# Pair loop of a decoder block on eight Trainium2 cores: sums copied ahead of the slot's exponential, last reciprocals behind short maxima, value products first, an output product two slots on

## The chip, the cores and the metric

The kernel runs as one program on all 8 NeuronCores of one Trainium2 chip. Every core works on its own half of one of four batch rows (512 of 1,024 positions). Each core has TensorE (PE in the profile, matrix products into the eight PSUM banks), VectorE (DVE), ScalarE (ACT), GpSimdE (POOL), SyncE (SP, here the issuer of the transfers) and 16 DMA engines. The metric is the device time in microseconds of the slowest core.

## The reference

One pre-norm decoder layer on `x` of 4 x 1024 x 512, in float32: a linear attention, a causal cross attention with 16 heads of 32, and a linear layer with a low-rank addition.

```python
x = x + attn(layernorm(x), Wq, Wk, Wv, Wo, bo)
x = x + xattn(layernorm(x), ctx, ctx, wq, wk, wv, wo, 1)
x = x + ffn(layernorm(x), kernel, bias, a, b)
...
def xattn(q, k, v, wq, wk, wv, wo, autoregressive_mask):
    qp = (q @ wq.T).reshape(-1, H, S, HD)
    kp = (k @ wk.T).reshape(-1, H, S, HD)
    vp = (v @ wv.T).reshape(-1, H, S, HD)
    scores = jnp.einsum('bhqd,bhkd->bhqk', qp, kp) * scale
    scores = jnp.where(causal, scores, -1e9)
    attn = jax.nn.softmax(scores, axis=-1)
    out = jnp.einsum('bhqk,bhkd->bhqd', attn, vp).reshape(-1, S, E)
    return out @ wo.T
```

The reshape makes "heads" out of consecutive rows, so a head's 1,024 queries are 64 rows of `x`, each cut into 16 pieces of 32.

## The kernel before

Up to about 165 us of the span the kernel does the linear attention, the projections of the cross attention and the weights of the last layer. The change lies behind that, in the **pair loop**: four pairs (0 to 3) of two heads each. A head (`hd` 0 or 1) has `U` = 8 units, so a pair has `NU` = 16 units k. For every unit there are, in order:

- a **first score product** (`first_pass`, L1494 on PE) with its mask (L1500), whose row maxima VectorE takes (L785, `mx`). Its width grows with k inside a head: 128, 256, up to 1,024 columns.
- a **second score product** (`second_pass`, L1520, mask L1526) with the maxima taken off, whose exponential ScalarE writes to SBUF (L1128, `pt`). Its width falls with k: 1,024 down to 128.
- additions of the exponentials into `total` by GpSimdE, for all but the last pair (L525 for the first two units of a head, L532 for the next six).
- a **value product** (`values`, L1545) into the accumulator `av`.

When a head's eight units are done, `sums` (L1565) multiplies `total` by ones into `den`, which lies in the same PSUM bank as `av`. ScalarE copies that bank to SBUF (`values_out`, L1175, `avd`). VectorE takes four **reciprocals** of the sums (`invert`, L795, one for each chunk c of 0 to 3) and multiplies (`normalize`, L800). ScalarE and VectorE split the result into a high and a low part (`high` L1163, `low` L844), and TensorE multiplies it with the output weights (`output`, four chunks c of three products, L31 to L33). VectorE adds this to the rows (L848), takes the statistics (`last_stats`, L557 to L562); GpSimdE takes the root (L449) and ScalarE normalizes, for the last linear layer (`feed`).

All engines run the same hand-written software pipeline by **slots**. `turn(p, more)` covers slots 10 to 25; slot s does the second product of unit s and the first product of the same unit one pair later, and the value products of two earlier units in every odd slot (`value_units`, L1529): slot 17 does units 14 and 15, slot 19 the first two of the next head. A turn therefore holds two **half-turns**, slots 10 to 17 and 18 to 25, and each begins with the `sums` of a finished head, at slot U+2 = 10 or NU+2 = 18. Numbered through, half-turns 1 and 2 belong to pair 0, 3 and 4 to pair 1, 5 and 6 to pair 2, 7 and 8 to pair 3. An engine executes its list in order, so an instruction that waits holds all that stands behind it. The waits that matter are in `second_pass` (L1503), `values` (L1533), `sums` (L1556) and `maxima` (L1569), all of TensorE; `t_exp` counts exponentials, `g_max` maxima, `o_out` copies by `values_out`, `s_add` GpSimdE's additions:

```python
def second_pass(p, k):
    ...
    pe.wait_ge(t_exp, n - 1)
    ...
    if k % U in (0, 1):
        pe.wait_ge(g_max, min(n + (NU - 1), PAIRS * NU))
...
def values(p, k):
    ...
    pe.wait_ge(t_exp, p * NU + (k + 1))
    ...
    if k % U == 0:
        pe.wait_ge(o_out, 2 * p + hd)
...
def sums(p, hd):
    ...
        pe.wait_ge(s_add, (2 * p + (hd + 1)) * (U - 2))
```

So the second product of units 16 and 17 waits for VectorE's maxima up to the 896- and the 1,024-column one, the first value product of a head for ScalarE's copy of the head before, and the sums for GpSimdE. The transposed maxima of pair 2's second head wait for an addition of VectorE to the rows (`y_done`). The maxima go on as bias rows: transposed (L1579), split by ScalarE (L1140) and VectorE (`nm_low`, L790), and sent through DRAM by SP into the operand of the second product. In the turn of pair 1 and later, `last_stats` adds one root per pair to GpSimdE's list, ahead of its first addition of the following pair (L542). For pair 3 VectorE adds the totals itself (L828, L839), and the last head's sums are made by TensorE beside the value products (L1551).

Of the kernel before, what the change touches and what calls it, by code (L numbers as in the profile page):

```python
# [20 lines left out]
C = D // P  # L21
# [21 lines left out]
def decoder(nc, x, cxT, Wq, Wk, WvT, Wo, bo, wqT, wkT, wvT, woT, w, bias, aT, b, ident_in, masks_in, out):  # L43
# [12 lines left out]
    U = R // 8  # L56
# [28 lines left out]
    with ctx:  # L85
# [469 lines left out]
        def _(v):  # L555
# [313 lines left out]
            def turn(p, more):  # L869
                for slot in range(FIRST, FIRST + NU):  # L870
# [9 lines left out]
                    if U + 3 <= slot < U + 3 + C and more > 0:  # L880
                        invert(p, 0, slot - (U + 3))
                    if slot == NU and more > 0:
                        normalize(p, 0)
                        if p > 0:
                            output(p - 1)
                    if slot == NU + 1 and more > 0 and p > 0:
                        last_stats(p - 1)
                    if slot == NU + 2 and more >= 1:
                        nm_low(p + 1, 1)
                        if more == 1:  # L890
                            first_sum(p + 1, 0)
                        low(p, 0)
                    if slot == NU + 3 and more > 0 and p > 0:
                        last_shift(p - 1)
                    if NU + 3 <= slot < NU + 3 + C and more > 0:
                        invert(p, 1, slot - (NU + 3))
                    if slot == NU + U and more > 0:
                        normalize(p, 1)
                        if p > 0:
                            turn_low(T + TQ + p - 1)  # L900
                    if slot == NU + U + 1 and more == 1:
                        last_residual(0)
# [46 lines left out]
        def _(act):  # L949
# [235 lines left out]
            def turn(p, more):  # L1185
                for slot in range(FIRST, FIRST + NU):
                    if slot // NU <= more:
                        unit(p + slot // NU, slot % NU)
                    if slot in (U + 2, NU + 2):
                        values_out(p, slot // U - 1)  # L1190
# [8 lines left out]
                    if slot == NU + 1 and more >= 1:  # L1199
                        high(p, 0)  # L1200
                        maxima(p + 1, 1)
# [63 lines left out]
        def _(pe):  # L1265
# [341 lines left out]
            def turn(p, more):  # L1607
                for slot in range(FIRST, FIRST + NU):
                    if slot == U + 2 or slot == NU + 2 and more > 0:
                        sums(p, slot // U - 1)  # L1610
                    if slot // NU <= more:
# [6 lines left out]
                    for n in value_units(slot):  # L1618
                        if n // NU <= more:
                            values(p + n // NU, n % NU)  # L1620
# [10 lines left out]
                    if slot == NU + 1 and more >= 1:  # L1631
# [3 lines left out]
                    if slot == NU + U + 1 and more == 1:  # L1635
                        output(p, 0)
                    if slot in (U + 2, U + 3) and more == 0:
                        for c in ((1, 2), (3,))[slot - (U + 2)]:
# [82 lines left out]
```

## Time and profile before

| | us |
|---|---|
| median of 3 runs | 279.35 (279.15 to 295.07) |
| the profiled execution | 279.54 |
| its span on the slowest core (core 2) | 277.7 |
| spans of the other cores | 274.7 to 276.9 |
| PE / DVE / ACT / POOL busy on core 2 | 252.8 / 162.8 / 139.6 / 121.0 |

The span runs from the first to the last instruction of a core; 1.84 us of the execution's time lie around it. Durations are those of the profiler; ends of matrix products are modelled, and the next one may start before the printed end of the one before it. "[0.72 <-ACT avd L1175]" says that the engine stood idle for 0.72 us before the instruction and that ScalarE's write of `avd` ended it. PEclk is the granted share of TensorE's clock: 1.00 is 2.4 GHz, 0.50 is 1.2 GHz.

### The profile page before, as it was taken

To read this page: it belongs to the slowest core of one execution; us is meant where nothing else is said; L and a number is where in the kernel's file an instruction comes from. 1 tells how busy PE (TensorE), PEld (TensorE's weight loads), DVE (VectorE), ACT (ScalarE), POOL (GpSimd) and SP (SyncE) were. 2 spreads that over 40 slices of the span, in tenths; PEclk is the share of its full clock that TensorE was granted. 3 is DMA by queue.
4 is the path that set the end of the run, shared out by engine and by line. 5 is a ranking of instruction groups with operands and counts; after the bars stand their busy time and mean duration, and the time that the engine had idled before them with its cause. 6 is when DMAs were issued, how large, how long until landed. Compare 5 with 4: busy or idle time off the path is not lost.

```text
span 277.7 us, 4774 instructions; the slowest of 8 cores (274.7 to 277.7 us)
## 1 busy us (share of the span) xinstructions
PE 252.8 (91%) x1828; PEld 189.7 (68%) x1828; DVE 162.8 (59%) x308; ACT 139.6 (50%) x227; POOL 121.0 (44%) x96
## 2 busy tenths in 40 slices
PE   1999989989999999999999789898798989969995
PEld 1777868868888757879877566555565656646774
DVE  2379954542336533471558735487777968872763
ACT  3579975074111811124063853697857865872310
POOL 2566765067300240014207128779784886300220
PEclk9999999999999999999999958999999999997999
DMA  6999800505410343204969355952520000010012
GB/s 157 314 308 221 269 19 2 151 15 136 97 56 0 101 126 115 76 0 153 220 148 221 65 147 118 153 117 59 99 40 3 2 4 4 4 41 0 2 38 78
DMA packets 36471, 26.93 MB, mean 97 GB/s; under 512 B 12096, under 2 KB 28096, under 8 KB 36448
## 3 DMA queue, kind: packets, MB, share of 16 engines
q1 hardware_dynamic: 35584, 26.22, 37.1%
q10 hardware_dynamic: 864, 0.39, 0.8%
q8 instruction: 15, 0.25, 0.4%
q14 instruction: 8, 0.07, 0.1%
HBM read 19.99 MB, written 5.83 MB: 93 GB/s over the span
## 4 chain that ended last, share of the span: by engine, by line
PE 59%; DVE 16%; issue 9%; ACT 6%; POOL 5%; DMA 2%; SPq 1%; ACTq 0%; DVEq 0%; POOLq 0%
PE psum L31 12%; PE psum L33 11%; PE psum L32 11%; DVE mx L785 7%; PE psum L1520 6%; PE psum L1545 5%; PE psum L1494 4%; PE psum L39 3%; DMA raw<-in_L_attn_Wo_dram 2%; PE psum L1276 2%; DVE avd L795 2%; PE psum L1416 2%; PE psum L1565 1%; POOL wk_lo L462 1%; PE psum L1500 1%
## 5 line engine op out<-in xcount | busy, mean ns | idle before, releaser
L785 DVE TENSOR_REDUCE mx<-psum 128x1 f32<-128x128 f32 (+3 forms) x64 | 47.0, 746 | 26.6 <-PE psum L1500 26.2
L1128 ACT ACTIVATE pt<-psum 128x1024 f32<-128x1024 f32 (+3 forms) x64 | 41.4, 653 | 33.9 <-PE psum L1526 33.6
L532 POOL TENSOR_TENSOR total<-total,pt 128x768 f32<-128x768 f32 (+5 forms) x36 | 41.9, 1165 | 6.5 <-ACT pt L1128 1.9
L1520 PE MATMUL psum<-qs,kg 98*128 98x512 f32 (+4 forms) x96 | 33.7, 412 | 3.6 <-DVE mx L785 3.5
L449 POOL TENSOR_TENSOR rstd<-mv,power 128x1 f32<-128x1 f32 x16 | 9.5, 594 | 58.0 <-DVE mv L562 58.0
L1494 PE MATMUL psum<-ks,qg 96*128 96x384 f32 (+4 forms) x96 | 29.1, 359 | 1.6 <-DVE mx L785 1.6
L1545 PE MATMUL psum<-pt,vt 128*32 128x32 f32 (+7 forms) x512 | 23.8, 299 | 3.9 <-ACT avd L1175 3.9
L1520 PEld LDWEIGHTS psum<-qs,kg 98*128 98x128 f32 x96 | 17.2, 204 | 12.3 <-issue 9.3
L1494 PEld LDWEIGHTS psum<-ks,qg 96*128 96x128 f32 x96 | 17.5, 199 | 3.3 <-DVE mx L785 2.2
L525 POOL TENSOR_TENSOR total<-pt 128x896 f32<-128x896 f32 x6 | 12.5, 2092 | 15.6 <-ACT pt L1128 15.6
L1545 PEld LDWEIGHTS psum<-pt,vt 128*32 128x32 f32 x512 | 12.6, 110 | 8.1 <-ACT pt L1128 4.1
L795 DVE RECIPROCAL avd<-avd 128x64 f32<-128x64 f32 x28 | 14.7, 534 | 4.2 <-ACT avd L1175 4.2
L1148 ACT ACTIVATE kg<-ks 96x512 fp32r<-96x512 f32 x16 | 16.9, 1082 | 0.0
L1500 PE MATMUL psum<-mask,identb 128*128 128x64 bf16 (+1 forms) x96 | 15.4, 215 | 0.0
L1526 PE MATMUL psum<-mask,identb 128*128 128x64 bf16 (+1 forms) x96 | 14.7, 210 | 0.0
L1500 PEld LDWEIGHTS psum<-mask,identb 128*128 128x128 bf16 x96 | 7.1, 102 | 10.8 <-issue 8.5
L1062 ACT ACTIVATE hT_hi<-psum 128x512 fp32r<-128x512 f32 x8 | 4.7, 598 | 18.7 <-PE psum L39 18.7
L31 PE MATMUL psum<-hT_hi,wk_hi 128*128 128x512 f32 x32 | 12.9, 402 | 0.9 <-DVE wk_lo L649 0.9
L31 PE MATMUL psum<-hT_hi,hn_hi 128*128 128x512 f32 x32 | 13.0, 408 | 0.1
L702 DVE TENSOR_TENSOR hT_lo<-psum,hT_hi 128x512 fp32r<-128x512 f32 x8 | 5.5, 691 | 12.6 <-ACT hT_hi L1062 12.5
L470 POOL TENSOR_TENSOR wk_lo<-raw,wk_hi 128x2048 fp32r<-128x2048 f32 x2 | 9.2, 4615 | 8.3 <-ACT wk_hi L1104 6.6
L33 PE MATMUL psum<-hT_hi,hn_lo 128*128 128x512 f32 x32 | 12.6, 392 | 0.0
(177 smaller groups left out, 653.1 us busy)
## 6 DMA issues: line engine op xcount, KB each, us to landing
ks<-qk SPq DMA_DIRECT2D x12, 256.0 KB, 6.7
qs<-qk SPq DMA_DIRECT2D x9, 256.0 KB, 4.6
raw<-in_L_attn_Wv_dram SPq DMA_DIRECT2D x4, 256.0 KB, 6.0
raw<-in_L_attn_Wo_dram SPq DMA_DIRECT2D x4, 256.0 KB, 6.5
xt<-in_x_dram SPq DMA_DIRECT2D x4, 256.0 KB, 7.6
ek<-in_L_attn_Wq_dram SPq DMA_DIRECT2D x1, 1024.0 KB, 10.4
xo<-in_x_dram SPq DMA_DIRECT2D x4, 256.0 KB, 11.7
ek<-in_L_attn_Wk_dram SPq DMA_DIRECT2D x1, 1024.0 KB, 15.5
```

The costliest lines, as they stand in the source:

```text
L31: pe.matmul(out, lh, rh, start=first, stop=False)
L32: pe.matmul(out, lh, rl, start=False, stop=False)
L33: return pe.matmul(out, ll, rh, start=False, stop=last)
L532: pool.tensor_tensor(out_, out_, probs(k), ALU.add).then_inc(s_add, 1)
L785: v.tensor_reduce(mx[:, k:k + 1], scores(k), mybir.AxisListType.XY, ALU.max, negate=True).then_inc(g_max, 1)
L795: v.reciprocal(o[hd][:, c, :], o[hd][:, c, :]).then_inc(rec_done, 1)
L1128: act.activation(probs(k), shifted(k), ACT.Exp, scale=SCALE).then_inc(t_exp, 1)
L1148: act.activation(out_, in_.bitcast(F32), ACT.Copy).then_inc(done, 1)
L1494: pe.matmul(out_[:, cs, :], qg[0:K, k, :], ks[p][0:K, cs, R * hd:R * hd + w_], start=True, stop=False)
L1500: last = pe.matmul(out_[:, cs, w_ - 8:w_], identb[:, :], mask[0][:, cs, :], start=False, stop=True)
L1520: pe.matmul(out_[:, cs, :], kg[0:K + 2, k, :], qs[p][0:K + 2, cs, R * hd + at:R * (hd + 1)], start=True, stop=False)
L1545: last = pe.matmul(av[HD * q:HD * (q + 1), :, at:R], vt[p][:, k, :], rhs[:, :, q, :], start=(at == 0), stop=(k % U == U - 1), skip_group_c ...
```

## The change

The edits lie all inside the pair loop; no instruction is added or dropped.

- ScalarE: `values_out` stands ahead of the slot's exponential in slots 10 and 18, no longer behind it.
- TensorE: in slots 17 and 25 of a turn (those with `slot % U == 1`) the value products stand ahead of the slot's score products.
- VectorE: the last reciprocal of a head (c = 3) moves from slot 14 or 22, ahead of the 1,024-column maxima, to slot 16 or 24, behind the next head's 128-column maxima and right ahead of `normalize`. In slot 24 `turn_low` moves ahead of both.
- All engines, pairs 1 and on: the transposed maxima of the second head (`maxima(p + 1, 1)`) are made in slot 18, not 17; on TensorE they now stand behind the sums, on ScalarE behind the copy and the exponential, and VectorE's part (`nm_low`) goes from slot 18 to 19.
- TensorE, last pair: the output product of pair 2 starts in slot 10 of pair 3's turn, behind the sums and the score product, with two chunks there and two in slot 11; before, its chunk 0 stood in slot 25 of the turn before.

```diff
@@ -877,27 +877,32 @@
                         if more >= 1:
                             nm_low(p + 1, 0)
                         low(p - 1, 1)
-                    if U + 3 <= slot < U + 3 + C and more > 0:
+                    if U + 3 <= slot < U + 3 + C - 1 and more > 0:
                         invert(p, 0, slot - (U + 3))
                     if slot == NU and more > 0:
+                        invert(p, 0, C - 1)
                         normalize(p, 0)
                         if p > 0:
                             output(p - 1)
                     if slot == NU + 1 and more > 0 and p > 0:
                         last_stats(p - 1)
                     if slot == NU + 2 and more >= 1:
-                        nm_low(p + 1, 1)
+                        if p == 0:
+                            nm_low(p + 1, 1)
                         if more == 1:
                             first_sum(p + 1, 0)
                         low(p, 0)
+                    if slot == NU + 3 and more >= 1 and p > 0:
+                        nm_low(p + 1, 1)
                     if slot == NU + 3 and more > 0 and p > 0:
                         last_shift(p - 1)
-                    if NU + 3 <= slot < NU + 3 + C and more > 0:
+                    if NU + 3 <= slot < NU + 3 + C - 1 and more > 0:
                         invert(p, 1, slot - (NU + 3))
                     if slot == NU + U and more > 0:
-                        normalize(p, 1)
                         if p > 0:
                             turn_low(T + TQ + p - 1)
+                        invert(p, 1, C - 1)
+                        normalize(p, 1)
                     if slot == NU + U + 1 and more == 1:
                         last_residual(0)
                     if more == 0:
@@ -1184,10 +1189,10 @@
 
             def turn(p, more):
                 for slot in range(FIRST, FIRST + NU):
+                    if slot in (U + 2, NU + 2):
+                        values_out(p, slot // U - 1)
                     if slot // NU <= more:
                         unit(p + slot // NU, slot % NU)
-                    if slot in (U + 2, NU + 2):
-                        values_out(p, slot // U - 1)
                     if slot == U + 4 and more >= 1:
                         gather_k(p + 1, 0, 0)
                     if slot == U + 5 and more >= 2:
@@ -1198,6 +1203,7 @@
                         gather_k(p + 1, 0, 1)
                     if slot == NU + 1 and more >= 1:
                         high(p, 0)
+                    if slot == NU + (1 if p == 0 else 2) and more >= 1:
                         maxima(p + 1, 1)
                     if slot == NU + 3 and more >= 1 and p > 0:
                         last_norm(p - 1)
@@ -1608,6 +1614,10 @@
                 for slot in range(FIRST, FIRST + NU):
                     if slot == U + 2 or slot == NU + 2 and more > 0:
                         sums(p, slot // U - 1)
+                    if slot % U == 1:
+                        for n in value_units(slot):
+                            if n // NU <= more:
+                                values(p + n // NU, n % NU)
                     if slot // NU <= more:
                         second_pass(p + slot // NU, slot % NU)
                     if slot // NU + 1 <= more:
@@ -1615,9 +1625,10 @@
                         first_mask(slot % NU)
                     if slot // NU <= more:
                         second_mask(slot % NU)
-                    for n in value_units(slot):
-                        if n // NU <= more:
-                            values(p + n // NU, n % NU)
+                    if slot % U != 1:
+                        for n in value_units(slot):
+                            if n // NU <= more:
+                                values(p + n // NU, n % NU)
                     if slot == NU + 5 and 0 < p < PAIRS - 1:
                         pe.wait_ge(nm_lo, 2 * p + 4)
                         if more == 1:
@@ -1628,14 +1639,12 @@
                     if slot == NU + 2 and more == 0:
                         turn_rows(T + TQ + PAIRS - 2)
                         feed(1, (0, 1))
-                    if slot == NU + 1 and more >= 1:
+                    if slot == NU + (1 if p == 0 else 2) and more >= 1:
                         maxima(p + 1, 1)
                     if 0 < p < PAIRS - 1 and U + 4 <= slot < U + 4 + C:
                         output(p - 1, slot - (U + 4))
-                    if slot == NU + U + 1 and more == 1:
-                        output(p, 0)
                     if slot in (U + 2, U + 3) and more == 0:
-                        for c in ((1, 2), (3,))[slot - (U + 2)]:
+                        for c in ((0, 1), (2, 3))[slot - (U + 2)]:
                             output(p - 1, c)
                     if slot == NU + U and more == 0:
                         for c in range(C):
```

TensorE's list at the end of half-turn 3 (slots 17 and 18 of pair 1), before; `pt,vt` are value products, `qs,kg` and `ks,qg` second and first score products, `ident,mx` the transposed maxima, `total,ones` the sums:

```order
L1520 MATMUL psum<-qs,kg 128x8x56 x2
L1494 MATMUL psum<-ks,qg 128x16x16
L1500 MATMUL psum<-mask,identb 128x16x8
L1526 MATMUL psum<-mask,identb 128x8x8 x2
L1545 MATMUL psum<-pt,vt 32x4x16 x4
L1545 MATMUL psum<-pt,vt 32x4x8 x4
L1579 MATMUL psum<-ident,mx 8x128
L1565 MATMUL psum<-total,ones 32x256 x4
L1520 MATMUL psum<-qs,kg 128x8x48 x2
```

And after the change (its lines are those of the changed file):

```order
L1551 MATMUL psum<-pt,vt 32x4x16 x4
L1551 MATMUL psum<-pt,vt 32x4x8 x4
L1526 MATMUL psum<-qs,kg 128x8x56 x2
L1500 MATMUL psum<-ks,qg 128x16x16
L1506 MATMUL psum<-mask,identb 128x16x8
L1532 MATMUL psum<-mask,identb 128x8x8 x2
L1571 MATMUL psum<-total,ones 32x256 x4
L1526 MATMUL psum<-qs,kg 128x8x48 x2
L1500 MATMUL psum<-ks,qg 128x16x24
L1506 MATMUL psum<-mask,identb 128x16x8
L1532 MATMUL psum<-mask,identb 128x8x8 x2
L1585 MATMUL psum<-ident,mx 8x128
```

The value products of units 14 and 15 went ahead of the score products of slot 17, and the transposed maxima behind those of slot 18.

VectorE's list at the end of half-turn 1 (slots 14 to 18 of pair 0), before:

```order
L785 TENSOR_REDUCE mx<-psum 128x1
L795 RECIPROCAL avd<-avd 128x64
L785 TENSOR_REDUCE mx<-psum 128x1 x2
L800 TENSOR_TENSOR avd<-avd 128x256
L785 TENSOR_REDUCE mx<-psum 128x1 x2
```

And after:

```order
L785 TENSOR_REDUCE mx<-psum 128x1 x3
L795 RECIPROCAL avd<-avd 128x64
L800 TENSOR_TENSOR avd<-avd 128x256
L785 TENSOR_REDUCE mx<-psum 128x1 x2
L790 TENSOR_TENSOR nmt<-psum,nmt 8x128
```

The reciprocal went behind the 1,024- and the 128-column maxima.

TensorE's list where pair 3's turn begins (from the end of slot 25 to slot 11), before; `wxo,oT` are output products, `pt,ones` the last head's own sums:

```order
L1545 MATMUL psum<-pt,vt 32x4x8 x4
L31 MATMUL psum<-wxo_hi,oT_hi 128x512
L32 MATMUL psum<-wxo_lo,oT_hi 128x512
L33 MATMUL psum<-wxo_hi,oT_lo 128x512
L1565 MATMUL psum<-total,ones 32x256 x4
L1520 MATMUL psum<-qs,kg 128x8x48 x2
L1526 MATMUL psum<-mask,identb 128x8x8 x2
L31 MATMUL psum<-wxo_hi,oT_hi 128x512
L32 MATMUL psum<-wxo_lo,oT_hi 128x512
L33 MATMUL psum<-wxo_hi,oT_lo 128x512
```

And after:

```order
L1532 MATMUL psum<-mask,identb 128x8x8 x2
L1571 MATMUL psum<-total,ones 32x256 x4
L1526 MATMUL psum<-qs,kg 128x8x48 x2
L1532 MATMUL psum<-mask,identb 128x8x8 x2
L31 MATMUL psum<-wxo_hi,oT_hi 128x512
L32 MATMUL psum<-wxo_lo,oT_hi 128x512
L33 MATMUL psum<-wxo_hi,oT_lo 128x512
```

The first chunk of the output product went behind the sums and the second score product of slot 10.

## Rows read from the trace of the kernel before

**Rows 1.** Stretches: length, busy PE, PEld, DVE, ACT, POOL; PEclk, DMA share, GB/s.

```profile
175.44:186.78 11.34, 9.94 (x123) 6.55 (x122) 7.99 (x14) 8.43 (x15) 9.25 (x7) 1.00 0.74 129
186.78:198.12 11.34, 9.94 (x122) 6.55 (x121) 8.53 (x15) 8.73 (x16) 9.25 (x7) 1.00 0.50 95
198.12:211.77 13.65, 12.63 (x135) 8.77 (x134) 9.53 (x17) 9.07 (x16) 9.00 (x7) 1.00 0.14 23
211.77:223.85 12.08, 10.42 (x127) 7.00 (x126) 11.50 (x21) 9.98 (x19) 9.52 (x8) 1.00 0.02 3
223.85:236.82 12.97, 12.23 (x131) 8.27 (x130) 9.19 (x17) 7.14 (x15) 9.00 (x7) 1.00 0.02 3
236.82:249.71 12.89, 10.23 (x113) 6.68 (x113) 10.26 (x21) 9.95 (x19) 3.15 (x3) 1.00 0.08 24
249.71:257.74 8.03, 8.03 (x61) 5.13 (x61) 1.79 (x4) 2.00 (x3) 0.00 (x0) 0.79 0.00 1
...
250.92:254.33 3.41, 3.41 (x17) 2.28 (x10) 0.46 (x1) 1.30 (x2) 0.00 (x0) 0.50 0.00 0
```

**Rows 2.** Waits from 175 to 250 us: total, times, longest.

```profile
PE psum L1545 <- ACT avd L1175: 3.9, 6, 0.7
```

**Rows 3.** Timeline of ScalarE where half-turn 2 begins: start, duration, instruction.

```profile
188.31 0.81 ACT L1128 ACTIVATE pt<-psum 128x768 f32<-128x768 f32 x1 [0.56 <-PE psum L1526]
189.01 0.59 ACT L1175 ACTIVATE avd<-psum 128x512 f32<-128x512 f32 x1
```

**Rows 4.** Timeline of TensorE around the same place.

```profile
185.44 0.64 PE L1520 MATMUL psum<-qs,kg 98*128 98x448 f32 x2 [0.63 <-DVE mx L785]
...
186.26 0.38 PE L1545 MATMUL psum<-pt,vt 128*32 128x64 f32 x16
...
186.78 0.64 PE L1565 MATMUL psum<-total,ones 128*32 128x256 f32 x8
...
189.75 1.02 PE L1545 MATMUL psum<-pt,vt 128*32 128x256 f32 x16 [0.72 <-ACT avd L1175]
```

**Rows 5.** The chain of waits through half-turn 2: start, length, what.

```profile
195.02 0.54 DVE avd L795
195.56 1.09 DVE mx L785
...
196.78 0.65 PE psum L1520 x2
```

**Rows 6.** Timeline of GpSimdE in half-turns 1, 2 and 4.

```profile
178.27 7.87 POOL L532 TENSOR_TENSOR total<-total,pt 128x768 f32<-128x768 f32 x6
187.37 2.09 POOL L525 TENSOR_TENSOR total<-pt 128x896 f32<-128x896 f32 x1 [1.23 <-ACT pt L1128]
...
212.84 0.55 POOL L449 TENSOR_TENSOR rstd<-mv,power 128x1 f32<-128x1 f32 x1 [3.84 <-DVE mv L562]
213.35 2.09 POOL L525 TENSOR_TENSOR total<-pt 128x896 f32<-128x896 f32 x1
215.59 7.64 POOL L532 TENSOR_TENSOR total<-total,pt 128x768 f32<-128x768 f32 x6
```

**Rows 7.** Timeline of VectorE in half-turns 4 and 5.

```profile
213.91 1.81 DVE L844 TENSOR_TENSOR oT_lo<-avd,oT_hi 128x256 fp32r<-128x256 f32 x1
...
225.99 0.40 DVE L844 TENSOR_TENSOR oT_lo<-avd,oT_hi 128x256 fp32r<-128x256 f32 x1
```

**Rows 8.** Timeline of TensorE at the end of half-turn 3.

```profile
211.57 0.27 PE L1579 MATMUL psum<-ident,mx 128*8 128x128 f32 x1 [0.30 <-DVE xt L848]
```

**Rows 9.** Timeline of TensorE in half-turn 6 and where pair 3's turn begins.

```profile
237.92 0.48 PE L31 MATMUL psum<-wk_hi,hT_hi 128*128 128x512 f32 x1
...
249.71 0.50 PE L31 MATMUL psum<-wxo_hi,oT_hi 128*128 128x512 f32 x1 [2.33 <-DVE oT_lo L844]
```

**Rows 10.** The same view as rows 1 for core 6, early in half-turn 1.

```profile
170.33:177.10 6.77, 6.24 (x37) 3.52 (x38) 1.78 (x4) 2.00 (x3) 5.06 (x4) 0.50 0.70 105
```

**Rows 11.** Core 6: timeline of TensorE where that stretch begins.

```profile
170.74 1.08 PE L1565 MATMUL psum<-total,ones 128*32 128x256 f32 x8 [1.23 <-issue]
```

## Prediction

> **What bounds the kernel now.** The busy shares tell little: TensorE is busy for 91% of the span and yet waits at the same places again and again. I read first the stretches from sums to sums, to see how long a half-turn is and which engine is full in it [rows 1]; then who waited for whom [rows 2]; then the timelines of one half-turn [rows 3 to 6].
>
> Half-turns 1 and 2 take 11.34 us each, with TensorE busy for 9.94 and GpSimdE for 9.25 [rows 1]. Three waits stand in such a period. (a) Sums start at 186.78 and end near 187.4 [rows 4], but ScalarE first does the slot's exponential from 188.31 and copies the sums only from 189.01 [rows 3]; the value products then start at 189.75, after TensorE stood for 0.72 us [rows 4]. This wait adds up to 3.9 us over six half-turns [rows 2]. (b) VectorE goes through maxima with a reciprocal behind each; the last reciprocal starts at 195.02 and holds the widest maxima until 195.5 [rows 5]. (c) The second product of unit 17 (and of 25) waits 0.63 us for those maxima, and the value products, which need nothing of them, stand behind it [rows 4].
>
> Half-turns 3 and 5 are another stage: TensorE is busy for 12.63 of 13.65 and 12.23 of 12.97 us [rows 1], since pair p-1's output product lies there. At pair 3's start TensorE waits 2.33 us for VectorE's low part [rows 9], and right after that its clock falls to 0.50 for 3.41 us [rows 1].
>
> **The change part by part.** Times are of the slowest core's trace; "-x" says by how much an event comes earlier.
>
> *Copy ahead of the exponential.* The sums end at 187.4, the copy takes 0.59 [rows 3, 4], so it would be done by 188.05, before the exponential can start at 188.31. The exponential loses nothing, and the first value product finds its copy: -0.72, plus the 0.07 of handing over, so -0.79 where TensorE sets the pace. If ScalarE comes late (half-turns 4 and 6, where the two wide exponentials come late), the exponential is held by at most the copy's 0.6. The score product that needs its bank stands behind the value products, which end near 190.75, 1.6 us behind that exponential's end [rows 3, 4], so I count it at nothing; without that slack it would be 0.6 in each of the two.
>
> *Value products first.* They need exponentials 14 and 15, for which the second product of slot 17 waits too, so no wait is added. Their 0.32 us (186.26 to the transposes at 186.58, 0.2 before the sums) fill the 0.63 of wait (c): -0.32 in half-turns 1, 2 and 4. In 3 and 5 nothing waits there and they only change places.
>
> *Last reciprocal later.* It takes 0.45 out of the maxima's chain [rows 5]; behind the 128-column maxima it delays `normalize`, which ScalarE needs only behind the exponentials of the next two units. So -0.45 in half-turns 1, 2 and 4. In half-turn 3 it delays the rows' statistics by the same 0.45, and that is paid below.
>
> The three together would bring a period of 11.34 down to 9.8. **GpSimdE does not allow that.** From the second unit's exponential on it adds for 2.09 + 0.15 + 7.87, some 10.1 us, here from 187.37 to 197.5 [rows 6]; the six additions I take from half-turn 1, the 0.15 from the gap ahead of 215.59. The sums wait for its last addition. So, half-turn by half-turn:
>
> - Half-turn 1: GpSimdE ends at 178.27 + 7.87 = 186.14 whatever the others do, as its start lies before the change. The sums move from 186.78 only to 186.24: -0.54; TensorE, 0.79 + 0.45 + 0.32, would be there at 185.3.
> - Half-turn 2: GpSimdE goes on at 186.25, not 187.37, and ends at 196.36. Sums at 196.4 for 198.12: -1.7 (TensorE alone: 196.1).
> - Half-turn 3, full TensorE: -0.79 for the copy. The transposed maxima, which waited 0.30 for VectorE's addition and took 0.2 [rows 8], now stand behind the sums: -0.5. Sums at 208.7 for 211.77: -3.0.
> - Half-turn 4: GpSimdE starts behind the root at 212.84, which waited for VectorE's statistics [rows 6]. These come 2.5 earlier by TensorE and 0.45 later by the moved reciprocal, so about -2.05. Additions from 211.3, 2.09 + 0.15 + 7.64 long: end at 221.2. Sums at 221.3 for 223.85: -2.5. Half a microsecond is given back, and TensorE, which is through at about 219.1 (208.7 + 12.08, less the three edits' 1.56), stands for 2.2 us.
> - Half-turn 5, full TensorE: -0.79, and 0.2 of transposes behind the sums: -3.5 at 236.82.
> - Half-turn 6: the copy's wait was only 0.33 here (3.9 less five times 0.72), of which the transposes take 0.2. ScalarE's exponentials then lead to the low part as before: the output product may start at 246.1 for 249.71, -3.6.
> - Pair 3's start: 8.03 us at a mean clock of 0.79 is 6.3 us of work at full rate [rows 1]. Sums, score product and mask are 1.1 of it (236.82 to 237.92 in half-turn 6 [rows 1, 9]) and now run inside the wait for the low part, whose 2.3 us shrink to about 1. What follows the wait is 5.2 us: -2.8, if the clock holds (1.1 moved, 1.7 of half clock gone). Sum: -6.4.
>
> Behind it nothing is touched, so the rest moves along: 279.54 - 6.4 = 273.1.
>
> *The transposed maxima a slot later* leave the DMA chain 0.5 to 1 us less slack; it starts at `nm_low` and is wanted six slots later, some 6 us; I count nothing. Bounds: 0, and 1 us if the rows come late in half-turn 6, where the slack shrinks most.
>
> *What the trace has no row for: the clock with the new waits.* Two cases of this trace set the bounds. The 0.72 us waits leave PEclk at 1.00 [rows 1]; the 2.33 us wait is followed by 0.50 [rows 1, 9], and on core 6 one of 1.23 us as well [rows 10, 11]. The new 2.2 us in half-turn 4 is as long as the one that is mended. A fall of 3.41 us costs up to 1.7 us where TensorE sets the pace, as in half-turn 5 behind it, and nothing where it waits anyway. I take 1.5, near the upper end, and one such fall: the low clock moves from pair 3's start to half-turn 5 (or stays, with the 1 us left there). 273.1 + 1.5 = 274.6; the median of the runs stood 0.19 under the profiled execution, so **274.4**.
>
> **The rivals.**
>
> 1. *No wait is long enough, so no fall.* VectorE's low part took 0.40 in half-turn 5 and 1.81 in half-turn 4, where it began inside GpSimdE's first addition (213.35 to 215.44) and ended 0.28 behind it [rows 6, 7]. The Trainium skill (SBUF — State Buffer, section on the two separate sides) states that the ports which the two engines share are an exclusive lock for a whole instruction; the trace agrees, with 1.81 against 0.40. After the change the two come within 0.2 us of each other. If VectorE is late, its chain loses 1.4 or more, TensorE reaches the sums of half-turn 4 at about 220.7, waits only 0.6 there, and GpSimdE's end is unchanged. Then 273.1 less 0.19 = 272.9. For it speaks the near tie, against it that VectorE comes first in my count.
> 2. *Two falls*, one behind half-turn 4 and one at pair 3's start, whose remaining wait of 1.0 us lies between 0.72 and 1.23: 275.9.
> 3. *The copy brings nothing in the full half-turns.* If it is late on ScalarE, half-turns 3 and 5 keep their 0.72: 274.4 + 1.6 = 276.0. Against it stands the free ScalarE between 187.5 and 188.3 [rows 3].
> 4. *Slower than before.* TensorE's new wait for GpSimdE in every half-turn (0.9 in the first by the count above, 0.3 in the second, more where GpSimdE is held by the lock) drops the clock again and again. Five falls at 1.5 instead of one that cost 1.7 before: 273.1 + 7.5 = 280.6, so 280.4. It decides from the point where waits near 0.9 bring a fall; the 0.72 waits stand against it.
>
> **How the numbers follow.** The forecast, one fall, has 0.47; no fall 0.28; two falls 0.13; no gain by the copy 0.07; slower 0.05. The low end lies 0.7 under the no-fall case, for chains that I rounded; the high end covers the two-fall case and part of the fourth rival: 272.2 to 277.0. About 2%, 5.6 us, is what a measurement of this kernel can tell from no change: that is 273.8. The no-fall case lies under it and a fifth of the forecast's spread, so faster 0.36; slower by over 2% would be above 284.9, beyond every case, 0.03; within 0.61.
>
> **What would show it.** Right: the copy 0.1 behind the sums and ahead of the exponential, no wait of value products for `avd`; sums of half-turns 1, 2 and 4 within 0.2 us of GpSimdE's last addition; half-turn 2 near 10.2 and half-turn 4 near 12.6 us long; the output product of pair 3's start behind one wait of about 1 us. Wrong: a fall of PEclk in half-turns 1 to 4 (fourth rival); GpSimdE done well before the sums, which would mean that another chain paces the half-turns; PEclk of 1.00 from half-turn 1 to pair 3's start (first rival); second score products of slots 20 or 24 that wait for an exponential or a transfer.

## The result, and the profile after

The changed kernel took 277.56 us (median of 7 runs), the kernel before 280.04 beside it: ratio 0.9885, interval 0.9847 to 0.9923. The medians are of all runs, while the ratio leaves out the slow ones (such as 295.07 us before and 290.64 after). The kernel is faster by 1.1%, clear of no change, but by less than the 2% within which the prediction put it with 0.61.

The forecast was 274.4, and the median lies 0.6 above the upper end of the range, 277.0. But the kernel before took 280.04 here, and the forecast had started from 279.35. Divided by 279.35, the forecast is 0.982 and its range 0.974 to 0.992; 0.9885 lies inside, in the upper half. About two thirds of the gain that was forecast came.

Each core's span with its mean granted clock, of the profile after (core 7 is the slowest):

```profile
core 1: 268.5 us, clock 0.994
core 2: 272.0 us, clock 0.974
...
core 4: 271.5 us, clock 0.981
...
core 6: 273.2 us, clock 0.969
core 7: 275.5 us, clock 0.969
```

Core 7 lost its clock once more than the others (below). I read core 6 first, which lost it only where the change brought it. The stretches of core 6 of after, half-turns 1 to 6, part of pair 3's start, and the fall alone; columns as in [rows 1]:

```profile
174.72:185.29 10.57, 9.82 (x123) 6.44 (x122) 8.40 (x14) 8.97 (x15) 9.02 (x7) 1.00 0.67 123
185.29:195.49 10.20, 9.82 (x121) 6.45 (x122) 8.26 (x15) 8.41 (x16) 9.03 (x7) 1.00 0.53 94
195.49:207.89 12.40, 12.40 (x132) 8.66 (x132) 8.66 (x14) 8.60 (x15) 9.02 (x7) 1.00 0.23 35
207.89:220.53 12.64, 10.19 (x130) 6.88 (x128) 11.43 (x24) 10.97 (x20) 9.66 (x9) 0.98 0.01 1
220.53:235.42 14.89, 14.89 (x128) 9.55 (x128) 8.83 (x15) 6.74 (x11) 8.83 (x7) 0.79 0.02 3
235.42:248.01 12.59, 11.63 (x127) 7.19 (x125) 11.69 (x22) 10.54 (x21) 4.08 (x3) 1.00 0.02 4
248.01:253.30 5.29, 5.29 (x49) 3.72 (x49) 1.79 (x4) 1.38 (x2) 0.00 (x0) 1.00 0.13 49
220.02:226.85 6.83, 6.32 (x38) 3.54 (x39) 2.23 (x5) 2.11 (x3) 5.13 (x4) 0.50 0.03 4
```

Against [rows 1], half-turns 1 to 3 are 0.77, 1.14 and 1.25 shorter, and pair 3's start holds its clock. Half-turn 4 is 0.56 longer, with TensorE busy for only 10.19 of it; half-turn 5 is 1.92 longer at a mean clock of 0.79, though TensorE never waits in it. What TensorE of core 6 waited for from half-turn 1 to pair 3's start (total, times, longest), all of it:

```profile
PE psum L1571 <- POOL total L532: 2.5, 1, 2.5
PE psum L1571 <- issue: 1.0, 2, 0.7
PE psum L31 <- DVE oT_lo L844: 0.9, 1, 0.9
```

The 3.9 us of [rows 2] are gone. L1571 is `sums` now, L1551 `values`, L1526 `second_pass`. Its timeline at the end of half-turn 1, at the end of half-turn 4 and at pair 3's start:

```profile
183.24 0.38 PE L1551 MATMUL psum<-pt,vt 128*32 128x64 f32 x16
183.54 0.67 PE L1526 MATMUL psum<-qs,kg 98*128 98x448 f32 x2
...
185.29 0.64 PE L1571 MATMUL psum<-total,ones 128*32 128x256 f32 x8 [0.71 <-issue]
...
187.48 1.02 PE L1551 MATMUL psum<-pt,vt 128*32 128x256 f32 x16
...
220.53 1.08 PE L1571 MATMUL psum<-total,ones 128*32 128x256 f32 x8 [2.45 <-POOL total L532]
...
248.01 0.51 PE L31 MATMUL psum<-wxo_hi,oT_hi 128*128 128x512 f32 x1 [0.87 <-DVE oT_lo L844]
```

The sums now wait where [rows 4] had waits for maxima and for the copy. ScalarE (first two rows below) copies ahead of the exponential; GpSimdE of the same core ends its additions 0.1 ahead of each of the sums, at 185.19, 195.39 and 220.43:

```profile
186.34 0.60 ACT L1180 ACTIVATE avd<-psum 128x512 f32<-128x512 f32 x1 [0.46 <-PE psum L1571]
186.83 1.46 ACT L1133 ACTIVATE pt<-psum 128x768 f32<-128x768 f32 x2
```

```profile
177.56 7.63 POOL L532 TENSOR_TENSOR total<-total,pt 128x768 f32<-128x768 f32 x6
185.50 2.11 POOL L525 TENSOR_TENSOR total<-pt 128x896 f32<-128x896 f32 x1 [0.31 <-ACT pt L1133]
187.75 7.64 POOL L532 TENSOR_TENSOR total<-total,pt 128x768 f32<-128x768 f32 x6
...
210.01 0.55 POOL L449 TENSOR_TENSOR rstd<-mv,power 128x1 f32<-128x1 f32 x1 [4.05 <-DVE mv L562]
210.53 2.17 POOL L525 TENSOR_TENSOR total<-pt 128x896 f32<-128x896 f32 x1
212.84 7.59 POOL L532 TENSOR_TENSOR total<-total,pt 128x768 f32<-128x768 f32 x6
```

In "[0.71 <-issue]" the view names no releaser; that the additions end 0.1 before the sums, as they do where GpSimdE is named, says who it was. All eight cores have this wait at the end of half-turn 4, of 2.44 to 2.48 us, and on all eight the clock falls to 0.50 around its end: for 6.83 us on five cores, for 3.41 on three. The stretches of core 4, one of the three, half-turn 5 and its fall:

```profile
220.02:233.62 13.60, 13.60 (x129) 8.86 (x129) 8.83 (x15) 6.75 (x11) 8.85 (x7) 0.87 0.02 4
...
221.24:224.65 3.41, 3.41 (x26) 1.81 (x25) 2.23 (x5) 1.67 (x3) 2.71 (x3) 0.50 0.04 2
```

Below, S1 is a core's first sums, where half-turn 1 begins. From S1 to the end of the span before took 102.1 to 102.3 us on cores without an early fall; after takes 97.1 to 97.2 with the fall of 3.41 (cores 1, 4, 5) and 98.5 to 99.5 with that of 6.83. Core 7 has a further fall, of 6.83 us, at S1 itself, and needs 101.2.

### The profile page after: what moved, and what is told of

It reads as the page before. It is cut to its first block, busy times and chain, and to the rows that moved or that the text cites. A ratio compares the mean times of both kernels' runs of the same rounds, so it can differ in the third digit from the quotient of the medians.

```text
span 275.5 us, 4774 instructions; the slowest of 8 cores (268.5 to 275.5 us)
## 1 busy us (share of the span) xinstructions
PE 254.2 (92%) x1828; PEld 190.3 (69%) x1828; DVE 163.3 (59%) x308; ACT 139.8 (51%) x227; POOL 120.9 (44%) x96
## 4 chain that ended last, share of the span: by engine, by line
PE 61%; POOL 9%; issue 8%; DMA 6%; ACT 5%; SPq 5%; DVE 5%; POOLq 0%; ACTq 0%; DVEq 0%
PE psum L31 11%; PE psum L33 10%; PE psum L32 10%; PE psum L1526 7%; PE psum L1551 6%; PE psum L1500 4%; PE psum L1282 4%; PE psum L39 3%; POOL total L532 3%; DMA vd<-vals 2%; SPq L291 2%; PE psum L1422 2%; PE psum L1571 1%; DMA raw<-in_L_attn_Wo_dram 1%; DMA qk<-qres_lo 1%
## 5 line engine op out<-in xcount | busy, mean ns | idle before, releaser
L1526 PE MATMUL psum<-qs,kg 98*128 98x512 f32 (+4 forms) x96 | 34.7, 422 | 1.9 <-DMA qs<-nmd 1.6
L449 POOL TENSOR_TENSOR rstd<-mv,power 128x1 f32<-128x1 f32 x16 | 10.4, 649 | 55.6 <-DVE mv L562 55.6
L1526 PEld LDWEIGHTS psum<-qs,kg 98*128 98x128 f32 x96 | 17.4, 208 | 11.6 <-issue 8.5
L1551 PE MATMUL psum<-pt,vt 128*32 128x32 f32 (+7 forms) x512 | 24.6, 307 | 0.0
L525 POOL TENSOR_TENSOR total<-pt 128x896 f32<-128x896 f32 x6 | 12.6, 2107 | 12.6 <-ACT pt L1133 12.6
L1551 PEld LDWEIGHTS psum<-pt,vt 128*32 128x32 f32 x512 | 12.4, 112 | 4.5 <-issue 0.9
L33 PE MATMUL psum<-hT_hi,hn_lo 128*128 128x512 f32 x32 | 12.6, 392 | 0.0
```

Source lines behind the costliest of these rows:

```text
L33: return pe.matmul(out, ll, rh, start=False, stop=last)
L1526: pe.matmul(out_[:, cs, :], kg[0:K + 2, k, :], qs[p][0:K + 2, cs, R * hd + at:R * (hd + 1)], start=True, stop=False)
L1551: last = pe.matmul(av[HD * q:HD * (q + 1), :, at:R], vt[p][:, k, :], rhs[:, :, q, :], start=(at == 0), stop=(k % U == U - 1), skip_group_c ...
```

## The experiments

**The root behind the first addition** (changed kernel; is GpSimdE's start behind the root what sets the 2.45 us wait?).

```diff
-                    if p >= 2 and k == 1:
+                    if p >= 2 and k == (2 if p < PAIRS - 1 else 1):
```

> The changed kernel with one edit: for pair 2 GpSimdE takes the root behind its first addition (slot 18 of pair 1's turn), not ahead of it. Theory: the 2.46 us for which TensorE waits at the end of half-turn 4 come from GpSimdE's late start behind the root, and that wait makes the clock fall in half-turn 5. Then the additions start about 1.6 us earlier, half-turn 4 shrinks from 12.64 to about 11.1 us, the wait to 1 us or less, PEclk stays at 1.00 in half-turn 5, which shrinks from 13.6 to 15.1 to about 12.0; the time falls by 3 to 4.5 us against the changed kernel, to 273 to 274.5. Rival A (the clock falls there for another reason, such as eight cores at full load): half-turn 4 shrinks, half-turn 5 keeps its fall, about 276. Rival B (VectorE's maxima or the transposed maxima, not GpSimdE, are last there): half-turn 4 stays at 12.6.

275.18 us, ratio to before 0.9726 (0.9671 to 0.9781), by the ratios some 4.4 us under the changed kernel. Core 0, GpSimdE in half-turn 4, then TensorE, then the stretches of half-turns 4 and 5:

```profile
209.49 2.10 POOL L525 TENSOR_TENSOR total<-pt 128x896 f32<-128x896 f32 x1 [3.29 <-ACT pt L1133]
211.56 0.73 POOL L449 TENSOR_TENSOR rstd<-mv,power 128x1 f32<-128x1 f32 x1
212.26 7.71 POOL L532 TENSOR_TENSOR total<-total,pt 128x768 f32<-128x768 f32 x6
```

```profile
220.07 0.64 PE L1571 MATMUL psum<-total,ones 128*32 128x256 f32 x8 [0.92 <-POOL total L532]
```

```profile
208.39:220.07 11.68, 10.56 (x130) 6.94 (x127) 11.36 (x24) 10.37 (x19) 9.76 (x8) 1.00 0.02 3
220.07:232.16 12.09, 12.09 (x128) 8.16 (x129) 8.74 (x15) 7.20 (x14) 9.01 (x7) 1.00 0.02 4
```

Half-turn 4 is 0.96 shorter, less than expected, as the root's own time still lies between the additions; the wait is 0.91 to 0.92 on all cores, no core falls behind it, and half-turn 5 takes 12.1 on all. The chain root, additions, sums is shown.

**Products in place of the wait** (changed kernel with 16 more products, 1.93 us, ahead of half-turn 5's sums; what they write is overwritten).

```diff
+                    if slot == U + 2 and p == 2:
+                        pe.wait_ge(o_out, 2 * p)
+                        for i in range(4):
+                            for q in range(4):
+                                pe.matmul(den[HD * q:HD * (q + 1), :, :], ones[:, :],
...
                     if slot == U + 2 or slot == NU + 2 and more > 0:
```

> The changed kernel with 16 products of ones by values added on TensorE ahead of the sums that begin half-turn 5; they write the PSUM half that the sums then overwrite, so the output is the same. They keep TensorE busy through about 2.3 of the 2.46 us of its wait. Theory (the wait drops the clock): half-turn 4 keeps its 12.6 us, PEclk stays at 1.00 behind it on nearly all cores and half-turn 5 takes about 12.0 us instead of 13.6 to 15.1. Rival A (another reason): PEclk falls to 0.50 in half-turn 5 as before. If GpSimdE were not last, the added 2.3 us would lengthen half-turn 4 by the same.

276.7 us in a single run. Core 6, TensorE at the end of half-turn 4, then the stretches of half-turns 4 and 5:

```profile
220.82 0.64 PE L1571 MATMUL psum<-total,ones 128*32 128x256 f32 x8 [0.62 <-issue]
```

```profile
208.15:220.82 12.67, 12.05 (x161) 7.81 (x159) 11.45 (x24) 10.98 (x20) 9.69 (x9) 1.00 0.02 3
220.82:232.91 12.09, 12.09 (x128) 8.16 (x128) 8.74 (x15) 6.70 (x11) 8.88 (x7) 1.00 0.02 3
```

Half-turn 4 stays at 12.66 to 12.68 on all cores, a wait of 0.61 to 0.63 is left, no clock falls there, half-turn 5 takes 12.1 on all eight. So the standing still brings the fall, not the work behind it: 13.6 less 12.1 is 1.5 us for the short fall, 14.6 to 15.1 less 12.1 is 2.5 to 3.0 for the long one.

**The copy alone** (kernel before, `values_out` ahead of `unit` in ScalarE's turn, as in the change).

> The kernel before with only the copy of the sums ahead of the slot's exponential. Theory: the first value product of a head no longer waits for the copy, half-turns 1 and 2 take 10.55 us instead of 11.34, 3 takes 12.86, 4 takes 11.55 (GpSimdE behind the root), 5 takes 12.2; from the first sums to the sixth 57.7 us instead of 61.4. The fall of the clock at pair 3's start stays. Rival (the exponential behind the copy comes late and holds the score products): 61.4 or more.

278.04 us in a single run. Half-turns 1 to 5 take 10.55, 10.56, 12.85, 12.08, 12.19 on core 0: 0.79 less each in 1, 2, 3 and 5, and nothing in 4 on most cores, where 11.55 was expected (11.85 on two cores). S1 to the sixth sums takes 58.2 where nothing else disturbs, for 61.4 before and 57.7 expected. The wait of 2.33 at pair 3's start stays, and the clock falls behind it on seven cores.

**The output product alone** (kernel before, with this part of the change only).

```diff
-                    if slot == NU + U + 1 and more == 1:
-                        output(p, 0)
...
-                        for c in ((1, 2), (3,))[slot - (U + 2)]:
+                        for c in ((0, 1), (2, 3))[slot - (U + 2)]:
```

> The kernel before with only pair 2's output product moved two slots on. Theory: up to the sixth sums all is as before (61.4 us from the first); the 1.1 us of sums, score product and mask run inside the wait for the low part, so that wait shrinks from 2.33 to about 1.2 us; the stretch from the sixth sums to the end shrinks by 1.1 us if the clock still falls behind that wait, by 2.8 us where it does not. Rival: the wait is moved, not filled, and the stretch stays at 40.9 us.

278.76 us in a single run. Core 0's TensorE at pair 3's start:

```profile
247.25 0.50 PE L31 MATMUL psum<-wxo_hi,oT_hi 128*128 128x512 f32 x1 [0.86 <-DVE oT_lo L844]
```

The 2.33 became 0.86, shorter than expected, and no clock falls there: S1 to the end takes 99.3 for 102.2, all of it behind the sixth sums.

**Both, without the other three parts.** The edit is the copy's part of the change's diff and the diff just above, on the kernel before.

> The kernel before with two parts of the change, the sums copied ahead of the exponential and the output product moved from pair 3's start. Theory (these two are the whole gain; the other three parts bring the wait of half-turn 4 and the clock fall behind it): first to sixth sums 58.2 us, no fall in half-turn 5 (12.2 us) and none at pair 3's start, first sums to the end of the span 95.8 on cores without a fall in half-turn 1, against 97.1 to 99.5 of the changed kernel; time 1 to 2.5 us under it (275 to 276.5). Rival (the other three are worth what the prediction counts, 0.32 and 0.45 in each of half-turns 1, 2 and 4, less the fall): no better than the changed kernel.

275.29 us, ratio 0.9817 (0.9779 to 0.9855). Core 3, half-turns 1 to 6:

```profile
173.93:184.49 10.56, 9.91 (x123) 6.47 (x122) 8.46 (x14) 8.53 (x15) 9.02 (x7) 1.00 0.73 135
184.49:195.05 10.56, 9.90 (x122) 6.49 (x122) 9.03 (x15) 8.78 (x16) 9.02 (x7) 1.00 0.57 110
195.05:207.89 12.84, 12.54 (x134) 8.69 (x134) 9.50 (x17) 9.10 (x16) 9.03 (x7) 1.00 0.17 27
207.89:219.95 12.06, 10.78 (x126) 6.95 (x126) 11.49 (x21) 10.14 (x19) 9.51 (x8) 1.00 0.02 3
219.95:232.11 12.16, 12.16 (x131) 8.20 (x130) 9.19 (x17) 7.19 (x14) 9.04 (x7) 1.00 0.02 3
232.11:244.62 12.51, 11.30 (x126) 7.08 (x125) 10.14 (x21) 10.45 (x21) 3.15 (x3) 1.00 0.08 24
```

S1 to the end: 95.8 on cores 3 and 4, where the changed kernel's best cores have 97.1. The other three parts gain 0.45 in half-turn 3 and up to 0.36 in half-turns 1 and 2 together, lose 0.6 in half-turn 4, and bring the fall of half-turn 5. The two intervals overlap (0.9847 to 0.9855), so the times alone barely tell the kernels apart; the stretches do.

**Reciprocals back, value products back, GpSimdE longer** (changed kernel, a single run each). The first undoes the move of the last reciprocals, the second that of the value products. The third gives GpSimdE one more instruction per head, whose tile nobody reads:

```diff
+                if k % U == 3:
+                    pool.memset(eq[:, :, :], 0.0)
```

> The changed kernel with the last reciprocal of each head put back in front of the maxima. Theory (GpSimdE's additions pace half-turns 1, 2 and 4; the moved reciprocal only delays the statistics that start half-turn 4's additions): half-turns 1 and 2 within 0.15 of the changed kernel's 10.55 and 10.2, half-turn 3 within 0.1 of 12.4, half-turn 4 at 12.2 to 12.3 for 12.64, its wait for GpSimdE at 1.9 to 2.0 for 2.45 (and the fall behind it on most cores still there). Rival (the maxima pace half-turns 1, 2 and 4, as the moved reciprocal's -0.45 was counted): half-turns 1, 2 and 4 each 0.45 longer.

Half-turns 1 and 2 take 21.1 together on cores 0, 2 and 7, for 20.7 to 20.8; half-turn 4 takes 12.17, 0.47 less, its wait 1.58 to 1.61, and seven cores still fall. Neither side was right: the theory had half-turns 1 and 2 unchanged, the rival had 0.45 in each. The move gains 0.35 in the two together and loses 0.47 in half-turn 4. Core 2:

```profile
220.66 1.08 PE L1569 MATMUL psum<-total,ones 128*32 128x256 f32 x8 [1.60 <-POOL total L532]
```

> The changed kernel with the value products back behind the score products in every slot. Theory (GpSimdE paces half-turns 1, 2 and 4): half-turns 1, 2 and 4 within 0.1 of the changed kernel's 10.55, 10.2 and 12.64, half-turns 3 and 5 within 0.1 too; only the wait of half-turn 4 is 0.3 shorter, 2.1 to 2.2 for 2.45. Rival (TensorE's own path paces them, as the -0.32 was counted): half-turns 1, 2 and 4 each 0.3 longer, S1 to end 1 us longer.

Core 0 takes 10.55, 10.19, 12.18 and 12.84 for half-turns 1 to 4. Half-turns 1 and 2 are as in the changed kernel, half-turn 3 is 0.22 shorter and half-turn 4 0.20 longer, which was not expected and leaves their sum where it was. The wait is 2.34 to 2.37. So the -0.32 was worth nothing here.

> The changed kernel with one more instruction on GpSimdE in each head's additions, a write of 1024 columns of an unused tile, which should take 0.5 to 1 us. Theory (GpSimdE paces half-turns 1, 2 and 4, TensorE half-turns 3 and 5): half-turns 1, 2 and 4 each longer by the instruction's own time within 0.15, half-turn 3 by less than 0.3. Rival (GpSimdE only happens to end near the sums): half-turns 1 and 2 unchanged within 0.2.

Core 3's GpSimdE in half-turn 1:

```profile
178.76 0.95 POOL L532 MEMSET eq<- 128x1024 f32 x1
```

The instruction took 0.95, 0.91 of it between its neighbours. Core 3's half-turns 1 to 4 take 11.13, 11.06, 12.40, 13.49. So +0.85 in half-turn 4 (wait 3.31), nothing in half-turn 3, and 1.42 in half-turns 1 and 2 together, not 1.8: GpSimdE had stood idle for 0.31 and 0.69 ahead of the first additions, and these gaps are gone, while 0.3 more stands behind each. GpSimdE sets half-turns 1, 2 and 4, with that much idle time to spare in 1 and 2.

**The bias rows first** (kernel with the root behind; SyncE's list). In the eight profiles that have the copy moved and not this edit, 21 of 64 cores show a wait of 0.6 us or more for bias rows 7.6 us behind S1, which before, 0.8 slower there, did not (in 19 the view names the transfer as what ended the product's wait, in two the wait of its weight load). Core 2 of the kernel with the root behind, TensorE, then SyncE's issue of the two stores:

```profile
182.95 0.95 PE L1526 MATMUL psum<-qs,kg 98*128 98x512 f32 x2 [1.33 <-DMA qs<-nmd]
```

```profile
174.77 4.10 SPq L396 DMA_DIRECT2D nmd<-nmt  x2
```

```diff
-            load_v(1)
             maxima(1, 0)
+            load_v(1)
```

> The kernel with the root behind the first addition, and SyncE's queue now issues the stores and reads of the bias rows ahead of the bulk load of the values in half-turn 1. Theory (the rows of unit 16's bias stand behind bulk transfers in the DMA queues; some cores' second product waits 0.9 to 1.3 us for them in half-turn 1 and the clock then falls): the rows land 0.8 to 1.5 us earlier after the sums of half-turn 1, the waits for them are under 0.5 us on all cores, no clock fall starts within half-turn 1, and the time is 0.5 to 1.5 us under that of the kernel with the root alone (275.2), so 273.7 to 274.7. Rival (the loads of keys and queries that were issued before hold the rows anyway): landing within 0.3 us of where it was, waits of 0.9 and more on two or three cores, 275.2.

274.94 us, ratio 0.9771 (0.9728 to 0.9814). No core of eight waits 0.6 us there any more, and the two stores' issue took 0.63 (core 6):

```profile
177.97 0.63 SPq L396 DMA_DIRECT2D nmd<-nmt  x2
```

The wait is gone as expected, but no gain in time is shown, as the interval overlaps that of the kernel with the root alone (0.9671 to 0.9781). In the profile core 2, the slowest, fell at S1 instead, behind a wait of 1.09 for GpSimdE.

> The same two parts, and SyncE issues the stores and reads of half-turn 1's bias rows ahead of the bulk load of the values. Theory: as the kernel with the two parts, without the waits of 0.7 to 1.4 us at unit 16 of half-turn 1, so half-turns 1 and 2 at 10.56 on all cores without a fall at the first sums, time 0 to 1 us under that of the two parts alone. Rival: the rows were not late there, and the two kernels agree within 0.3%.

The same edit on the kernel with the two parts: 273.67 us, ratio 0.9757 (0.9723 to 0.9792). No core waits for bias rows, half-turns 1 and 2 are within 0.03 of 10.56 on all, S1 to the end is 95.8 to 95.9 on six. Of the other two, core 2 fell at pair 3's start and core 3 in the last 2 us of its span. The kernel of the experiment just above (all five parts of the change, the root behind, the rows first) has 94.6 to 94.7 on its seven cores without a fall at S1. So the three other parts, which lost in the changed kernel, are worth 1.2 us together with the root's move.

**Products ahead of the first sums** (kernel with the root behind and the rows first). Eight products, as in the second experiment, at the first sums (`slot == U + 2 and p == 0`).

> The kernel with the root behind the first addition and the rows first, with 8 more products of 256 columns (0.9 us of them; what they write is overwritten) ahead of the first sums, those that open half-turn 1. Theory (the fall of 6.83 us at the first sums, on one core of eight in most runs, follows TensorE's wait of 1.0 to 1.3 us for GpSimdE's last addition there): no clock fall starts within 2 us of the first sums on any core, the sums come at most 0.9 us later where there was no wait, and the median is 0 to 2.5 us under that of the kernel without them (274.9), since its slowest core is no longer one that fell. Rival (the fall there has another cause, as it comes on cores with waits of 1.05 to 1.25 and stays away on others with the same): one or two cores still fall.

272.87 us, ratio 0.9737 (0.9707 to 0.9768): the lowest median in us, though as a ratio the kernel with the root alone, 0.9726, is level with it. No core's clock falls between S1 and the last 0.5 us of its span, and S1 to the end is 94.5 to 94.7 on all eight. Two cores of it; their spans differ in what lies ahead of S1 (171.8 to 177.2):

```profile
core 2: 266.3 us, clock 1.000
...
core 4: 271.8 us, clock 0.980
```

The median lies 2.1 under that without the products, but before was 1.1 faster beside it too (280.27 for 281.35). By the ratios the difference is 0.9 us and the intervals overlap, so no gain in time is shown. That the falls at S1 go is supported by one profile of eight cores, of which only cores 0 and 7 had lost their clock for 3.41 us some 12 us ahead, as most cores that fall at S1 have (last section).

## Why the forecast was right in its steps, and which term was too small

- **The copy**: right. -0.79 in half-turns 1, 2, 3 and 5 of the copy alone; it began 0.4 behind the sums, not 0.1, which still was early enough.
- **Values first**: counted as part of what GpSimdE would not allow; the runs show nothing left of its -0.32. In half-turn 3, where it was counted at nothing, it cost 0.22, which half-turn 4 gave back.
- **The last reciprocal**: of its -0.45, 0.35 came over half-turns 1 and 2 together, and the 0.45 it costs in the statistics was paid in full (0.47). No net gain.
- **GpSimdE sets half-turns 1, 2 and 4**: right. Forecast near 10.2 and 12.6 for half-turns 2 and 4, measured 10.20 and 12.64; its wait was counted as 2.2 and is 2.45. Half-turn 1 took 10.57 for the 10.8 counted, as the six additions took 7.63 and not the 7.87 of [rows 6].
- **The tie of VectorE and GpSimdE** (rival 1): VectorE came first, as counted: the low part began at 210.31, the first addition not until 210.53, and the low part took 0.42 where it had taken 1.81 [rows 7], some 1.4 less. By the Trainium skill (SBUF — State Buffer, section on the two separate sides) whichever of the two engines starts first holds the ports that they share for its whole instruction, and the other is blocked. The trace agrees in the 0.42, but not in all: GpSimdE's root had run since 210.01 and ended at 210.56, and did not hold the low part up. The low part's row:

```profile
210.31 0.42 DVE L844 TENSOR_TENSOR oT_lo<-avd,oT_hi 128x256 fp32r<-128x256 f32 x1
```

- **Pair 3's start**: right. 0.87 of wait for "about 1", no fall; from the output product to the end 25.1 for 27.9 to 28.0, so -2.85 for -2.8.
- **The sum without a fall**, -6.4 from 102.2 to 95.8: core 6 of the kernel with products in place of the wait has 95.6.
- **The fall**: right place, wrong size. "I take 1.5, and one such fall" held for a fall of 3.41 us, the only length I costed, and three cores paid just that. On five it lasted 6.83 us and cost 2.5 to 3.0. The longer kind stood in [rows 10], 6.77 us of core 6 at 0.50, and I read it for the wait ahead of it and not for its length. This is the term that was too small: 1.5 counted, 2.5 to 3.0 measured on five cores. What sets the length stays open; the last section has what goes with it.
- **The slowest core**: the sum was made on a core without an early fall. Core 7 of after fell at S1 and took 12.80 for half-turn 1, 2.2 more. Before has the same on cores 5 and 6 ([rows 11] is one), so it is no effect of the change, but it belongs in a forecast of a maximum over eight cores. With it and the long fall, core 7's 101.2 from S1 to the end lies 3.8 above the forecast's 97.4 (102.3 less 6.4, and 1.5 for the fall), though 1.0 below the 102.2 it would have had to beat. That these early falls follow TensorE's wait for GpSimdE at S1 is supported by the last experiment, on one profile, and not shown. That the ratio still lies in the range owes something to its width: the range was drawn to hold a second fall at pair 3's start, and the second fall of core 7 came at S1.
- **The bias rows** were counted at nothing, with a bound of 1 us in half-turn 6. The lateness came in half-turn 1, where the bulk loads run, and on some cores only.

Of the rivals, the third and the first are out. The fourth's waits of 0.7 at the sums are there, and no core of after fell behind one in half-turn 1 or 2 (of 51 waits of 0.57 to 0.86 us at the sums, over the profiles of the last section, one was followed by a fall); what it feared came from the 2.45 in place of many short ones. The second fall of rival 2 did not come at pair 3's start.

## What to carry to other kernels

Before several waits of one engine are cut at once, find the engine that paces the stage. In the change as it was made two of the five parts brought the whole gain, and the other three turned theirs into one wait long enough to drop the clock. Then relieve that engine before the cuts are given up: with the root behind GpSimdE's first addition the same three parts went along with 1.2 us less from S1 to the end. Cost a clock fall by every length that the trace shows on any core, and make the sum for the slowest core of all, with the disturbances that come to some of them. A stage that gets faster needs its transfers earlier: look at the queue that issues them.

## What the runs showed of the hardware

How often the granted clock went to 0.50 behind a wait of TensorE, counted at the places named, over all profiles but that of the longer GpSimdE:

| wait, us | where | cores | fell |
|---|---|---|---|
| 0.57 to 0.86 | sums at the ends of half-turns 1 and 2; half-turn 4 with products in the wait | 51 | 1 |
| 0.86 to 0.92 | half-turn 4 with the root behind; pair 3's start with the output product moved alone or with the copy | 48 | 1 |
| 0.94 to 0.97 | S1 | 4 | 0 |
| 1.02 to 1.24 | S1 | 20 | 11 |
| 1.01 to 1.48 | bias rows in half-turn 1 | 14 | 5 |
| 1.58 to 1.61 | half-turn 4, reciprocals back | 8 | 7 |
| 2.32 to 2.48 | half-turn 4 of after and with the values back; pair 3's start of before and with the copy alone | 32 | 30 |

So the length of the wait does not decide alone. Of the 20 cores in the row of 1.02 to 1.24, 13 had had a fall of 3.41 us that began between 158 and 163 us, and 10 of these fell again at S1; of the seven without one, a single core did. No run here separates the earlier fall from the wait.

Behind these waits a fall lasted 3.41 or 6.83 us, in two cases 10.24. At the sums that end half-turn 4, its length went with its beginning: on the four cores with 3.41 us (three of after, one with the values back) it began 1.0 to 1.4 us behind the end of the wait, on the 19 with 6.83 us between 1.3 ahead of that end and 0.5 behind it. What sets the beginning no run here shows.

The two stores of bias rows that took 0.63 us to issue in one order of SyncE's list took 4.10 in another, behind a bulk load (core 2; 2.99 and 3.49 on cores 3 and 0 of the same profile).
